# Own-key value products of a paged attention kernel: four 32-row matmuls into four PSUM banks in place of one block-diagonal matmul

## The chip, the cores and the metric

The kernel runs on one core of a Trainium2 chip. Times are device microseconds (us) of one execution of the whole kernel. The engines are PE (TensorE: matmuls and transposes; PEld is its weight loads), ACT (ScalarE), DVE (VectorE), POOL (GpSimd) and SP (SyncE, which issues DMAs). SBUF is the working memory of 128 partitions. PSUM is the memory that PE writes; it has 8 banks of 512 fp32 columns.

## The reference

Four layers are added one after another to x of shape (64, 32, 512). The one that the change touches is the third, attention over a paged key and value cache:

```python
q = rope(rmsnorm(einsum('bsd,ed->bse', x, Wq).reshape(64, 32, 32, 128), q_norm_w), pos)
k = rope(rmsnorm(einsum('bsd,ed->bse', x, Wk).reshape(64, 32, 8, 128), k_norm_w), pos)
v = einsum('bsd,ed->bse', x, Wv).reshape(64, 32, 8, 128)
k_all = concatenate([k_cache[block_table].reshape(64, 512, 8, 128), k], axis=1)   # 512 cached keys, 32 own keys
v_all = concatenate([v_cache[block_table].reshape(64, 512, 8, 128), v], axis=1)
scores = einsum('bqhd,bkhd->bhqk', q, repeat(k_all, 4)) / sqrt(128)               # 4 query heads share a key head
probs = softmax(where(valid, scores, -1e30), axis=-1)
o = einsum('bhqk,bkhd->bqhd', probs, repeat(v_all, 4)).reshape(64, 32, 4096)
x = x + einsum('bse,de->bsd', o, Wo)
```

## The kernel before

The kernel has stages, one after another: the first two layers, the projections to v, q and k, then attention with the first half of the output projection, then the second half and the fourth layer. Attention is the longest: its scores start at 726.4 us and the last unit's at 2188 us. The change lies in it alone.

Attention is cut into 512 units, one for each batch row (64) and key head (8). A unit holds 128 query rows: 4 query heads of 32 positions. It has 512 cached keys and 32 own keys, 544 in all. For each unit, in order:

- `split_k` (ACT L714, with the low part on DVE and POOL L281) and `split_q` (POOL L546, L548) make a high and a low part of keys and queries, four units ahead.
- `score` (PE L1209): six matmuls write 544 columns of scores into `scores[u % 2]`, one of two pairs of PSUM banks. It waits for `s_mx`, the maximum of the unit two before.
- `masked_max` (DVE L974) masks and writes them to SBUF with the row maximum; `exps` (ACT L720) takes the exponent with the row sum; `inverse` (DVE L980) and `normalise` (DVE L985, L986) divide. The 32 own columns go to a buffer `po_sb` that collects four units.
- `turn_p` (PE L1092): four transposes of the 512 cached columns into `pT[u % 2]`, one of two banks; ACT copies them to SBUF (L756, semaphore `s_evA`).
- `values` (PE L1236): four products of 128 keys with the turned probabilities, into a quarter of one bank `oP`. One bank collects four units, which are half of a batch row.

Every fourth unit the own keys are added for all four units at once. The 128x128 `po_sb` is transposed (L1220), which gives 32 rows for each of the four units; ACT copies each 32-row strip to its own 128 columns of `pTo_sb`, 128x512, which POOL has zeroed once (four instructions at L762, semaphore `s_evB`). One matmul of 128 rows and 512 columns, the block-diagonal product (L1245, `s_po`), then adds all four own contributions into `oP`. Then `out_heads` (ACT) copies `oP` out: for the first half of a batch row to `oT_hi` (L731, with `out_low`, DVE L992, for the low part), for the second to `o_st` (L735). fp32 products run as two passes: each matmul instruction of L1236 and L1245 stands twice in the trace.

Each engine runs its own list; step u (0 to 31, four batch rows) is written out by hand in `step`. PE's step u is: score of unit u+2, `turn_p` of unit u, some heads of the output projection of the last four batch rows (L1251, in steps 30, 31 and 0 to 4, by `WO_AT`), `values` of unit u-1. In a step with u % 4 == 0 `turn_p` comes last, behind the own product. ACT's step is: `split_k` of u+4, then in steps u % 4 == 0 `exps` of u+2 and `out_heads`, then the copy of unit u's turned probabilities, then `exps` of u+2 in the other steps. DVE's is: `inverse` of u+1, `masked_max` of u+2, `normalise` of u+1, `split_k` of u+4, and `out_low` in steps u % 8 == 4. POOL's is `split_q` of u+4, which waits for score u+2 (`s_qk`) because two buffers are used in turn, and in steps u % 8 from 2 to 5 a gather of cached values (L511) for a later batch row.

Of the kernel before, what the change touches and what calls it, by code (L numbers as in the profile page):

```python
# [35 lines left out]
P = 128  # L36
# [36 lines left out]
def build(nc, x, cond_row, id_row, bt_row, idx_pages, seq_tok, seq_all, w0, w3, wb, bias,  # L73
# [3 lines left out]
    with ctx:  # L77
# [106 lines left out]
        pTo_sb = inC(4 * P)  # L184
# [37 lines left out]
        S = [ctx.enter_context(nc.psum_tensor(f"S{i}", [P, 1024], F32)) for i in range(2)]  # L222
        bank4 = [ctx.enter_context(nc.psum_tensor(f"bank{i}", [P, 512], F32)) for i in range(4, 8)]
        bank = [S[0][:, 0:512], S[0][:, 512:1024], S[1][:, 0:512], S[1][:, 512:1024]] + [b[:, :] for b in bank4]
        pT, oP, yP = bank[4:6], bank[6], bank[7]
        S0 = 512 - 9 * PSIZE
        scores = [S[i][:, S0:S0 + KW] for i in range(2)]
# [254 lines left out]
        def _(pool):  # L482
# [91 lines left out]
            pool.wait_ge(s_tq, QKB * NT)  # L574
            nc.gpsimd.memset(pTo_sb, 0.0).then_inc(s_ones, 1)
# [17 lines left out]
        def _(act):  # L593
# [129 lines left out]
            def out_heads(g, u):  # L723
# [3 lines left out]
                if q % 2 == 0:  # L727
                    if q == 0:
                        ge(act, s_wo, g)
                    b = q // 2  # L730
                    nc.scalar.copy(oT_hi.rearrange("p (r n) -> p r n", n=P)[:, :, b * C:(b + 1) * C],  # L731
                                   oP.rearrange("p (r s) -> p r s", s=C)).then_inc(s_ohi, 1)
                else:
                    ge(act, s_ostst, g * (16 * BT) + 16 * (q // 2))
                    nc.scalar.copy(o_st, oP).then_inc(s_ost, 1)  # L735
# [46 lines left out]
            for u in range(ROT):  # L782
                if u == 3:
                    act.wait_ge(s_ones, 6)
# [8 lines left out]
            for u in range(ROT, UG):  # L793
                step(NT - 1, u)
            out_heads(NT - 1, UG)
# [23 lines left out]
        def _(dve):  # L819
# [148 lines left out]
            def masked_max(n, u, b):  # L968

                if u % HK == 0:  # L970
# [4 lines left out]
                    out=p_sb[u % 4], in0=scores[u % 2], in1=mask[u // HK % 2][:], scale=-SCALE, scalar=3e38,  # L975
# [12 lines left out]
            def out_low(g, b):  # L988
# [3 lines left out]
                nc.vector.tensor_tensor(oT_lo.rearrange("p (r n) -> p r n", n=P)[:, :, at], oP.rearrange("p (r s) -> p r s", s=C),  # L992
                                        oT_hi.rearrange("p (r n) -> p r n", n=P)[:, :, at].bitcast(F32), ALU.subtract)\
                    .then_inc(s_oev, 1)
# [94 lines left out]
        def _(pe):  # L1089
# [111 lines left out]
            def score(n, u):  # L1201
# [3 lines left out]
                ge(pe, s_mx, n - 1)  # L1205
                halves = (slice(0, 9 * PSIZE), slice(9 * PSIZE, KW))
                for m, (q, k) in enumerate(((q_hi, k_hi), (q_hi, k_lo), (q_lo, k_hi))):
                    for at in halves:
                        last = nc.tensor.matmul(scores[u % 2][:, at], q[u % 2], k[u % 2][:, at],  # L1209
# [3 lines left out]
            def turn_p(g, u):  # L1213
                n = g * UG + u
                pe.wait_ge(s_p, n + 1)
                ge(pe, s_evA, n - 1)
                transposes(pT[u % 2], p_sb[u % 4]).then_inc(s_ta, 1)
                if u % 4 == 3:
                    pe.wait_ge(s_evA, n)
                    nc.tensor.transpose(pT[0][:, 0:P], po_sb[u // 4 % 2], ident[:]).then_inc(s_tb, 1)  # L1220

            def values(g, u):
# [12 lines left out]
                for m in range(4):  # L1235
                    last = nc.tensor.matmul(oP[:, j * P:(j + 1) * P], v_sb[b][:, m, u % HK * D:(u % HK + 1) * D],  # L1236
                                            pT_sb[u % 2][:, m * P:(m + 1) * P],
# [144 lines left out]
```

## Time and profile before

| what | value |
|---|---|
| time, three runs | 2405.97, 2406.7, 2408.63 us (median 2406.7) |
| span of the profiled execution | 2408.5 us |
| PE busy | 2319.6 us, 96% of the span |
| PEld, DVE, ACT, POOL busy | 83%, 73%, 68%, 59% |
| mean granted TensorE clock | 0.994 of full speed |
| own product L1245 | 256 passes, 594 ns each (median) |
| evictions L762 | 512, 257 ns each (median) |

The span is from the first to the last instruction of the profiled execution; its device time is not listed apart from the three runs, and the span lies at their upper end. PE's matmuls are pipelined, so that a pass of 128 columns stands with some 275 ns though the next one starts about 110 ns later: a busy PE is not yet a full PE.

### The profile page before, as it was taken

What the parts mean: (1) busy time and instruction counts of PE and PEld (TensorE: products, weight loads), DVE (VectorE), ACT (ScalarE), POOL (GpSimd) and SP (SyncE); (2) the same over time, 40 slices, a digit from 0 to 9 for tenths busy, and PEclk for the clock granted to TensorE, in tenths of its full rate; (3) what the DMA queues carried; (4) which work ended last, traced back from release to release, by engine and by line L of the source; (5) the groups of instructions that cost most, each with busy time, mean ns of one, the idle gap of its engine ahead of it and who ended that gap; (6) DMA issues with size and microseconds to landing.
All of it is one profiled execution on the core that took longest, in us unless ns stands there. A gap on an engine that the chain in (4) does not pass through costs nothing.

```text
span 2408.5 us, 57141 instructions
## 1 busy us (share of the span) xinstructions
PE 2319.6 (96%) x14624; PEld 2006.1 (83%) x14624; DVE 1763.3 (73%) x5422; ACT 1629.7 (68%) x4605; POOL 1411.4 (59%) x2250
## 2 busy tenths in 40 slices
PE   8999999999998899999999999999999999998999
PEld 5778888888887788888888888888888888887777
DVE  3435777777778887887887887887887887886332
ACT  4324666666667887887887887887877877876221
POOL 1003444444447787887877877877877877872000
PEclk9999999999998999999999999999999999999999
DMA  4335333333348677876867867767767767775332
GB/s 162 95 110 165 98 101 102 117 98 101 101 120 265 207 239 221 257 231 220 262 226 226 260 226 229 255 223 236 251 223 234 251 219 241 248 220 191 109 131 100
DMA packets 347958, 455.94 MB, mean 189 GB/s; under 512 B 34506, under 2 KB 280842, under 8 KB 343695
## 3 DMA queue, kind: packets, MB, share of 16 engines
q1 hardware_dynamic: 308398, 315.83, 41.6%
q0 software_dynamic: 36864, 134.23, 17.0%
q10 hardware_dynamic: 2528, 4.29, 0.5%
q14 instruction: 141, 1.15, 0.2%
q8 instruction: 27, 0.44, 0.1%
HBM read 374.53 MB, written 79.69 MB: 189 GB/s over the span
## 4 chain that ended last, share of the span: by engine, by line
PE 65%; POOL 15%; issue 10%; ACT 6%; DVE 2%; DMA 1%; POOLq 0%; ACTq 0%; SPq 0%; DVEq 0%
PE S L1168 22%; PE bank L1236 8%; PE S L1251 7%; PE S L1209 7%; PE bank L1251 7%; PE bank L1092 7%; POOL k_lo L281 5%; POOL q_hi L546 4%; POOL regK L511 4%; POOL q_lo L548 3%; PE S L1122 2%; ACT regC L720 2%; PE bank L1245 2%; ACT regC L762 1%; ACT regC L756 1%
## 5 line engine op out<-in xcount | busy, mean ns | idle before, releaser
L1236 PE MATMUL bank<-regC,regK 128*128 128x128 f32 x4096 | 548.7, 277 | 31.9 <-DVE oT_lo L992 24.4
L1236 PEld LDWEIGHTS bank<-regC,regK 128*128 128x128 f32 x4096 | 507.4, 192 | 56.8 <-DVE oT_lo L992 36.0
L974 DVE CUSTOM_DVE_ANT_0 regC<-S,mask 128x544 f32<-128x544 f32 x512 | 367.8, 718 | 143.9 <-issue 139.1
L714 ACT CAST k_hi<-regK 128x544 fp32r<-128x544 f32 x512 | 330.4, 645 | 183.6 <-PE S L1209 165.2
L1092 PE MATMUL bank<-ident,regC 128*128 128x128 f32 x2688 | 409.3, 275 | 12.7 <-DVE regC L986 9.1
L720 ACT ACTIVATE regC<-regC,nmx 128x544 f32<-128x544 f32 x512 | 384.7, 751 | 44.7 <-DVE nmx L974 31.8
L1092 PEld LDWEIGHTS bank<-ident,regC 128*128 128x128 f32 x2688 | 320.8, 140 | 110.4 <-issue 66.9
L531 POOL TENSOR_TENSOR regC<-regC 128x256 f32<-128x256 f32 x320 | 244.4, 785 | 277.9 <-DVE regC L943 277.9
L546 POOL TENSOR_TENSOR q_hi<-regC,ones 128x128 fp32r<-128x128 f32 x512 | 262.5, 513 | 223.5 <-PE S L1209 219.8
L943 DVE SCALAR_TENSOR_TENSOR regC<-S,rstd,regK 128x128 f32<-128x128 f32 x1280 | 345.9, 343 | 16.7
L281 POOL TENSOR_TENSOR k_lo<-regK,k_hi 128x192 fp32r<-128x192 f32 x512 | 342.3, 669 | 12.6 <-ACT k_hi L714 12.6
L281 DVE TENSOR_TENSOR k_lo<-regK,k_hi 128x352 fp32r<-128x352 f32 x512 | 336.2, 657 | 2.9 <-ACT k_hi L714 2.9
L986 DVE TENSOR_SCALAR regC<-regC,rinv 128x512 f32<-128x512 f32 x512 | 329.0, 643 | 0.0
L1168 PE MATMUL S<-w_hi,x2T_hi 128*128 128x512 f32 x768 | 316.2, 412 | 1.2 <-ACT regC L665 1.2
L756 ACT COPY regC<-bank 128x512 f32<-128x512 f32 x512 | 299.6, 585 | 2.8 <-PE bank L1092 2.8
L1168 PE MATMUL S<-w_hi,x2T_lo 128*128 128x512 f32 x768 | 301.1, 392 | 0.0
L548 POOL TENSOR_TENSOR q_lo<-regC,q_hi 128x128 fp32r<-128x128 f32 x512 | 277.2, 541 | 40.1
L1168 PE MATMUL S<-w_lo,x2T_hi 128*128 128x512 f32 x768 | 300.5, 391 | 0.0
L511 POOL DMA_INDIRECT regK<-v_cache,idx x256 | 270.4, 1056 | 39.5 <-issue 17.9
L677 ACT ACTIVATE regC<-S 128x128 f32<-128x128 f32 x640 | 168.5, 278 | 184.0 <-PE S L1168 172.4
L1209 PE MATMUL S<-k_hi,q_hi 128*128 128x288 f32 (+1 forms) x1024 | 256.5, 332 | 20.9 <-POOL k_lo L281 10.8
L1209 PE MATMUL S<-k_hi,q_lo 128*128 128x288 f32 (+1 forms) x1024 | 213.2, 290 | 0.0
(124 smaller groups left out, 3934.9 us busy)
## 6 DMA issues: line engine op xcount, KB each, us to landing
regK<-kT_cache SPq DMA_DIRECT2D x1024, 128.0 KB
qkT_d<-regC SPq DMA_DIRECT2D x160, 256.0 KB, 2.3
regC<-qkT_d SPq DMA_DIRECT2D x64, 512.0 KB
oT_d<-regC SPq DMA_DIRECT2D x64, 256.0 KB
regK<-oT_d SPq DMA_DIRECT2D x16, 1024.0 KB, 5.5
regC<-wqk SPq DMA_DIRECT2D x10, 1024.0 KB, 5.4
v_d<-regC SPq DMA_DIRECT2D x32, 256.0 KB, 2.3
regK<-qkT_d SPq DMA_DIRECT2D x64, 128.0 KB
```

Source lines behind the costliest of these rows:

```text
L281: return engine.tensor_tensor(lo, k_sb[b][:, slots, h, :], hi.bitcast(F32), ALU.subtract)
L511: nc.gpsimd.indirect_dma_start(out=v_sb[par][:, m, :], out_offset=None, in_=v_cache, in_offset=bass.IndirectOffsetOnAxis(ap=idx[k][:, m:m ...
L546: nc.gpsimd.tensor_tensor(q_hi[u % 2], q, ones[:], ALU.mult).then_inc(s_qhi, 1)
L548: nc.gpsimd.tensor_tensor(q_lo[u % 2], q, q_hi[u % 2].bitcast(F32), ALU.subtract)
L720: nc.scalar.activation(p, p, ACT.Exp, bias=nmx[:, u % 4:u % 4 + 1], scale=-1.0, accum_out=rs[:, u % 4:u % 4 + 1]).then_inc(s_exp, 1)
L943: last = nc.vector.scalar_tensor_tensor(out=dst[t % 2][:, h, :], in0=bank[t % 4][:, h * D:(h + 1) * D], scalar=rstd[:, t % 4, h:h + 1], in ...
L974: nc.vector.tensor_tensor_reduce(out=p_sb[u % 4], in0=scores[u % 2], in1=mask[u // HK % 2][:], scale=-SCALE, scalar=3e38, op0=ALU.add, op1 ...
L1092: last = nc.tensor.transpose(dst[:, c * P:(c + 1) * P], src[:, c * P:(c + 1) * P], ident[:])
L1168: last = nc.tensor.matmul(bank[t % 4], a[:, c, rows], w[k][:, cols], start=(c == 0 and m == 0), stop=(c == HC - 1 and m == 2))
L1209: last = nc.tensor.matmul(scores[u % 2][:, at], q[u % 2], k[u % 2][:, at], start=(m == 0), stop=(m == 2))
L1236: last = nc.tensor.matmul(oP[:, j * P:(j + 1) * P], v_sb[b][:, m, u % HK * D:(u % HK + 1) * D], pT_sb[u % 2][:, m * P:(m + 1) * P], start= ...
L1251: done = nc.tensor.matmul(dst, o[a][:, rows], w[c][:, cols], start=(first and m == 0), stop=(last and m == 2))
```

## The change

The own-key product becomes four matmuls of 32 rows, one for each unit of the four: rows r*32 to r*32+31 of `vo_sb` and of the turned own probabilities, into a PSUM bank of its own for each unit, in columns 0 to 127. `oP` therefore takes four banks, and a unit's cached-value products go to its bank. `pTo_sb` is 128x128 and is filled by one ACT copy in place of four; the zeroing by POOL goes. To free the banks, `scores` and `pT` have one buffer in place of two: `score` waits for the maximum of the unit just before, and `turn_p` for the copy of the unit just before. The own probabilities are transposed into the same single `pT`, so this moves (`turn_own`, `own_turned`): from behind `turn_p` in step u % 4 == 3 to the head of the next step, on PE and on ACT, behind the copy of that unit. `out_heads` and `out_low` read from four banks.

```diff
-        S = [ctx.enter_context(nc.psum_tensor(f"S{i}", [P, 1024], F32)) for i in range(2)]
...
-        pT, oP, yP = bank[4:6], bank[6], bank[7]
+        S = ctx.enter_context(nc.psum_tensor("S", [P, 1024], F32))
+        oP = ctx.enter_context(nc.psum_tensor("oP", [P, 2048], F32))
...
+        pT, yP = bank[6], bank[7]
...
+        o_heads = oP[:, :].rearrange("p (j q r s) -> p j q r s", j=4, q=4, s=C)[:, :, 0, :, :]
...
-            pool.wait_ge(s_tq, QKB * NT)
-            nc.gpsimd.memset(pTo_sb, 0.0).then_inc(s_ones, 1)
...
+            def own_turned(g, u):
+                act.wait_ge(s_tb, g * HK + u // 4)
+                ge(act, s_po, g * HK + (u // 4 - 1))
+                nc.scalar.copy(pTo_sb, pT[:, 0:P]).then_inc(s_evB, 1)
...
             def step(g, u):
                 n = g * UG + u
                 fixed = isinstance(n, int)
+                if u % 4 == 0 and not (fixed and n == 0):
+                    own_turned(g, u)
...
-                nc.scalar.copy(pT_sb[u % 2], pT[u % 2]).then_inc(s_evA, 1)
-                if u % 4 == 3:
-                    act.wait_ge(s_tb, g * HK + (u // 4 + 1))
-                    ge(act, s_po, g * HK + u // 4)
-                    for r in range(4):
-                        rows = slice(r * C, (r + 1) * C)
-                        last = nc.scalar.copy(pTo_sb[rows, r * P:(r + 1) * P], pT[0][rows, 0:P])
-                    last.then_inc(s_evB, 1)
+                nc.scalar.copy(pT_sb[u % 2], pT).then_inc(s_evA, 1)
...
-                ge(pe, s_mx, n - 1)
+                ge(pe, s_mx, n)
...
             def turn_p(g, u):
                 n = g * UG + u
                 pe.wait_ge(s_p, n + 1)
-                ge(pe, s_evA, n - 1)
-                transposes(pT[u % 2], p_sb[u % 4]).then_inc(s_ta, 1)
-                if u % 4 == 3:
-                    pe.wait_ge(s_evA, n)
-                    nc.tensor.transpose(pT[0][:, 0:P], po_sb[u // 4 % 2], ident[:]).then_inc(s_tb, 1)
+                if u % 4:
+                    ge(pe, s_evA, n)
+                else:
+                    ge(pe, s_evB, g * HK + u // 4)
+                transposes(pT, p_sb[u % 4]).then_inc(s_ta, 1)
+
+            def turn_own(g, u):
+                pe.wait_ge(s_evA, g * UG + u)
+                nc.tensor.transpose(pT[:, 0:P], po_sb[(u - 4) // 4 % 2], ident[:]).then_inc(s_tb, 1)
...
-                    nc.tensor.matmul(oP, vo_sb[b][:, at:at + D], pTo_sb, start=False, stop=True).then_inc(s_po, 1)
+                    for r in range(4):
+                        rows = slice(r * C, (r + 1) * C)
+                        last = nc.tensor.matmul(oP[:, r * 512:r * 512 + P], vo_sb[b][rows, at:at + D], pTo_sb[rows, :],
+                                                start=False, stop=True)
+                    last.then_inc(s_po, 1)
...
             def step(g, u, before):
                 n = g * UG + u
                 fixed = isinstance(n, int)
+                if u % 4 == 0 and not (fixed and n == 0):
+                    turn_own(g, u)
                 if not (fixed and n + 2 >= NU):
                     score(n + 2, u + 2)
```

## Rows read from the trace of the kernel before

**Rows 1.** Busy time by engine in stretches: start and end, length, then each engine.

```profile
1560.80:1651.90 91.10, 87.92 (x652) 79.79 (x650) 75.70 (x233) 73.05 (x169) 71.65 (x116) 1.00 0.73 237
...
1502.50:1517.90 15.40, 14.37 (x115) 13.25 (x114) 14.71 (x45) 13.67 (x34) 13.51 (x22) 1.00 0.63 206
```

**Rows 2.** Timeline, PE: start, length, line, operation, tiles, count, [idle before].

```profile
1496.88 0.50 PE L1209 MATMUL S<-k_hi,q_hi 128*128 128x288 f32 x2
...
1498.62 1.02 PE L1245 MATMUL bank<-regC,regK 128*128 128x512 f32 x2
...
1499.48 0.60 PE L1092 MATMUL bank<-ident,regC 128*128 128x128 f32 x4
...
1501.64 1.13 PE L1236 MATMUL bank<-regC,regK 128*128 128x128 f32 x8 [0.37 <-ACT regC L756]
...
1502.53 0.50 PE L1209 MATMUL S<-k_hi,q_hi 128*128 128x288 f32 x2
...
1517.92 0.49 PE L1209 MATMUL S<-k_hi,q_hi 128*128 128x288 f32 x2 [0.63 <-issue]
...
1521.70 0.60 PE L1092 MATMUL bank<-ident,regC 128*128 128x128 f32 x4
...
1552.85 1.16 PE L1236 MATMUL bank<-regC,regK 128*128 128x128 f32 x8 [0.49 <-DVE oT_lo L992]
...
1566.00 0.60 PE L1092 MATMUL bank<-ident,regC 128*128 128x128 f32 x4
```

**Rows 3.** Timeline, POOL: first and last of 20 instructions; the 19 later ones wait for no PE.

```profile
1503.60 0.46 POOL L546 TENSOR_TENSOR q_hi<-regC,ones 128x128 fp32r<-128x128 f32 x1 [0.82 <-PE S L1209]
...
1517.06 0.77 POOL L281 TENSOR_TENSOR k_lo<-regK,k_hi 128x192 fp32r<-128x192 f32 x1
```

**Rows 4.** Timeline, PE, in the first stage: a switch of the array's shape.

```profile
72.00 0.60 PE L1092 MATMUL bank<-ident,regK 128*128 128x128 f32 x4
...
72.53 1.09 PE L1114 MATMUL bank<-regK 128*64 128x128 f32 x8
...
73.54 0.50 PE L1122 MATMUL S<-wb_hi,x1T_hi 128*128 128x512 f32 x1
...
73.88 0.40 PE L1122 MATMUL S<-wb_lo,x1T_hi 128*128 128x512 f32 x1
```

**Rows 5.** Timeline, ACT.

```profile
1496.75 1.06 ACT L762 COPY regC<-bank 32x128 f32<-32x128 f32 x4
...
1499.56 0.75 ACT L720 ACTIVATE regC<-regC,nmx 128x544 f32<-128x544 f32 x1 [0.34 <-DVE nmx L974]
...
1500.43 0.59 ACT L735 COPY regC<-bank 128x512 f32<-128x512 f32 x1
...
1500.91 0.59 ACT L756 COPY regC<-bank 128x512 f32<-128x512 f32 x1
...
1519.73 0.75 ACT L720 ACTIVATE regC<-regC,nmx 128x544 f32<-128x544 f32 x1
...
1520.77 0.59 ACT L735 COPY regC<-bank 128x512 f32<-128x512 f32 x1 [0.20 <-PE bank L1245]
...
1521.26 0.59 ACT L756 COPY regC<-bank 128x512 f32<-128x512 f32 x1
...
1565.57 0.59 ACT L756 COPY regC<-bank 128x512 f32<-128x512 f32 x1
```

**Rows 6.** Timeline, DVE.

```profile
1496.41 0.71 DVE L974 CUSTOM_DVE_ANT_0 regC<-S,mask 128x544 f32<-128x544 f32 x1
...
1498.71 0.16 DVE L980 RECIPROCAL rinv<-rs 128x1 f32<-128x1 f32 x1 [0.22 <-ACT regC L720]
...
1498.80 0.72 DVE L974 CUSTOM_DVE_ANT_0 regC<-S,mask 128x544 f32<-128x544 f32 x1
...
1518.97 0.72 DVE L974 CUSTOM_DVE_ANT_0 regC<-S,mask 128x544 f32<-128x544 f32 x1
...
1549.77 0.16 DVE L980 RECIPROCAL rinv<-rs 128x1 f32<-128x1 f32 x1 [0.31 <-ACT regC L720]
```

More of the change, by code:

```diff
@@ L219, in build @@
         hold = sb("hold", [P, 4])
-        S = [ctx.enter_context(nc.psum_tensor(f"S{i}", [P, 1024], F32)) for i in range(2)]
-        bank4 = [ctx.enter_context(nc.psum_tensor(f"bank{i}", [P, 512], F32)) for i in range(4, 8)]
-        bank = [S[0][:, 0:512], S[0][:, 512:1024], S[1][:, 0:512], S[1][:, 512:1024]] + [b[:, :] for b in bank4]
-        pT, oP, yP = bank[4:6], bank[6], bank[7]
+        S = ctx.enter_context(nc.psum_tensor("S", [P, 1024], F32))
+        oP = ctx.enter_context(nc.psum_tensor("oP", [P, 2048], F32))
+        bank2 = [ctx.enter_context(nc.psum_tensor(f"bank{i}", [P, 512], F32)) for i in range(6, 8)]
+        bank = [S[:, 0:512], S[:, 512:1024]] + [oP[:, i * 512:(i + 1) * 512] for i in range(4)] + [b[:, :] for b in bank2]
+        pT, yP = bank[6], bank[7]
         S0 = 512 - 9 * PSIZE
-        scores = [S[i][:, S0:S0 + KW] for i in range(2)]
+        scores = S[:, S0:S0 + KW]
+        o_heads = oP[:, :].rearrange("p (j q r s) -> p j q r s", j=4, q=4, s=C)[:, :, 0, :, :]
         s_ids, s_const, s_late = sem("s_ids"), sem("s_const"), sem("s_late")
@@ L974, in masked_max @@
                 nc.vector.tensor_tensor_reduce(
-                    out=p_sb[u % 4], in0=scores[u % 2], in1=mask[u // HK % 2][:], scale=-SCALE, scalar=3e38,
+                    out=p_sb[u % 4], in0=scores, in1=mask[u // HK % 2][:], scale=-SCALE, scalar=3e38,
                     op0=ALU.add, op1=ALU.min, accum_out=nmx[:, u % 4:u % 4 + 1]).then_inc(s_mx, 1)
@@ L991, in out_low @@
                 at = slice(b * C, (b + 1) * C)
-                nc.vector.tensor_tensor(oT_lo.rearrange("p (r n) -> p r n", n=P)[:, :, at], oP.rearrange("p (r s) -> p r s", s=C),
-                                        oT_hi.rearrange("p (r n) -> p r n", n=P)[:, :, at].bitcast(F32), ALU.subtract)\
-                    .then_inc(s_oev, 1)
+                lo, hi = (o.rearrange("p (j r n) -> p j r n", j=4, n=P)[:, :, :, at] for o in (oT_lo, oT_hi))
+                nc.vector.tensor_tensor(lo, o_heads, hi.bitcast(F32), ALU.subtract).then_inc(s_oev, 1)
             def residual(g):
@@ L1208, in score @@
                     for at in halves:
-                        last = nc.tensor.matmul(scores[u % 2][:, at], q[u % 2], k[u % 2][:, at],
+                        last = nc.tensor.matmul(scores[:, at], q[u % 2], k[u % 2][:, at],
                                                 start=(m == 0), stop=(m == 2))
@@ L1235, in values @@
                 for m in range(4):
-                    last = nc.tensor.matmul(oP[:, j * P:(j + 1) * P], v_sb[b][:, m, u % HK * D:(u % HK + 1) * D],
-                                            pT_sb[u % 2][:, m * P:(m + 1) * P],
-                                            start=(j == 0 and m == 0), stop=False)
+                    last = nc.tensor.matmul(oP[:, j * 512:j * 512 + P], v_sb[b][:, m, u % HK * D:(u % HK + 1) * D],
+                                            pT_sb[u % 2][:, m * P:(m + 1) * P], start=(m == 0), stop=False)
                 last.then_inc(s_pv, 1)
@@ L1301, in _ @@
                 step(NT - 1, u, None)
+            turn_own(NT - 1, UG)
             values(NT - 1, UG - 1)
```

11 lines of the change are left out of this document (5 added, 6 removed).

## The prediction, on record before the changed kernel ran

> **What bounds the kernel now.** I read the windows view first: over one block of 32 steps, 1560.80 to 1651.90 us, PE is busy 87.92 of 91.10 us at a granted clock of 1.00, and the other three work 72 to 76 us [rows 1]. So PE looks like the bound, and the clock plays no part. The second window corrects that: in 15.40 us PE works 14.37, DVE 14.71, ACT 13.67 and POOL 13.51 us [rows 1]. Outside the steps with the output projection four engines are almost full at once, and a stage like that is slowed by any new wait between two of them. The block is my unit of account: attention is 16 of them, and all but the first look alike in the timeline.
>
> The timelines show what holds PE in a block. The reader is to see three patterns.
>
> First, two stretches of a block are set by POOL. Score 12 starts at 1502.53 and score 18 at 1517.92 [rows 2], 15.39 us later. POOL begins its parts for unit 14 at 1503.60, just after score 12 ends, waits for PE no more, and ends the parts for unit 18 at 1517.06 + 0.77 = 1517.83 [rows 3], 0.09 us before score 18, where PE had idled 0.63 us [rows 2]. Four gathers make POOL's steps that long. Steps 18 to 23 repeat this. In these 12 steps PE waits for POOL at the end, whatever it saves inside, and a new wait of less than that idle time costs nothing either.
>
> Second, in steps u % 4 == 0 a chain runs from the own product over ACT: `out_heads`, then the copy of the turned unit, then `values`. In step 16 `out_heads` starts at 1520.77, released by the own product, and the copy runs from 1521.26 to 1521.85 [rows 5]; PE had begun the next unit's transposes at 1521.70 [rows 2], into the other bank.
>
> Third, in steps 8 and 28 the same chain starts late, since its exponent waits for a late maximum: 0.34 us at 1499.56 [rows 5]. That maximum waits behind a reciprocal that stood 0.22 us (0.31 us in step 28) for ACT [rows 6], which was late by its four evictions of 1.06 us [rows 5]. PE then idles 0.37 us for the copy, 0.49 us for `out_low` in step 28 [rows 2].
>
> **The change part by part.** *Own product.* Today it holds PE from 1498.62 to 1499.48, where the transposes start [rows 2]: 0.86 us. It becomes four products in two passes each, eight passes of 128 columns. Four passes of that width in a row take 0.60 us, eight 1.09 us [rows 4]; with some 0.27 us in the last one's tail, one starts 0.11 us after another. Eight in a row are 0.87 us, so the cut alone saves nothing; only products that run side by side in their own rows do. Two passes' time, 0.22 us, is the least. The two passes of one product share rows, and in program order only a product's second pass can lie beside the next one's first: 5 x 0.11 = 0.55 us. No row shows passes side by side.
>
> The array must also change its shape and change back. The nearest rows are the 64-column matmuls of the first stage: the first starts 0.53 us after the transposes' first, where four passes need 0.44 us; the way back is 73.54 - 72.53 = 1.01 us for eight passes that need 0.87 us, and 1.01 - 0.87 leaves 0.14 us, of which 0.05 is the eight passes' own slow start, while the first pass behind them lasts 0.50 us and the second 0.40 [rows 4]. That is about 0.09 + 0.05 going and 0.09 + 0.05 coming, where of the last 0.10 I count half since transposes follow here: 0.28 us. So the own product will hold PE between 0.22 + 0.28 = 0.50 and 0.87 + 0.28 = 1.15 us. I take the middle case, 0.55 + 0.28 = 0.83 us: the streaming of columns, not the loads, spaces the passes, so that rows of their own ought to overlap, but the shape's switch is in the trace and its gain is not. The direct saving is then 0.03 us in place of the 0.64 us that a quarter of the columns would suggest.
>
> The Trainium skill speaks for the change and against it. "TensorE: Matmul & The Clock Gate", Part 3, has matmuls in different row groups run at once and reports 3.07 times for four of 32 rows and 512 columns; as an estimate from that figure the passes would take 0.87 / 3.07 = 0.28 us and the block would come out near the lower bound below. "TensorEngine Tiling (Array Packing)", Key Properties, says that a change of tiling mode drains the engine; by this rule, the trace agrees, with 0.09 us at either end of the 64-column matmuls [rows 4]. No run here yet shows the first.
>
> *One buffer for the turned probabilities.* In the steps of the second pattern `turn_p` of the next unit must now wait for the copy. In step 16 that is back at 1521.85; PE restarted 0.14 us after such a copy in step 8 (the copy ends at 1500.91 + 0.59 = 1501.50 [rows 5], `values` starts at 1501.64 [rows 2]). So the transposes start at 1521.99 in place of 1521.70: 0.29 us late, and everything of PE behind them. In step 0 the copy ends at 1565.57 + 0.59 = 1566.16 [rows 5] against 1566.00 [rows 2]: 0.30 us. There are four such steps in a block, 0, 4, 16 and 24, each within 0.08 us of these; I take 0.29 us each. In steps 0 and 4 the chain starts at the own product's end, so that what this saves or loses comes off or on in full. In 16 and 24 a faster product helps little: the exponent started at 1519.73, `out_heads` follows an exponent after 0.87 us at best (1499.56 to 1500.43), that is at 1520.60, and today it starts at 1520.77 [rows 5]. At most 0.17 us comes off; a slower product counts in full.
>
> In step 8 the copy was late already, and there ACT's relief helps. The reciprocal's 0.22 us wait goes [rows 6], since the exponent no longer stands behind the four evictions; the maximum, and with it the chain, comes 0.22 us earlier, but `values` now has four transposes ahead of it, 0.44 us. Net 0.22 us later. In step 28 the wait that goes is 0.31 us [rows 6]: the copy is back 0.31 us earlier, today 0.29 us before `values` at 1552.85 [rows 2], so 0.60 us before; restart and transposes take 0.14 + 0.44 us. Net nothing. Steps 12 and 20 have the same form but lie in POOL's stretches.
>
> In other steps the copy follows its transposes at once and PE has `values` and a score to do before the next ones; there the wait costs nothing.
>
> *One buffer for scores.* `score` stands on PE ahead of `turn_p` and `values`, so a late maximum holds both, and POOL's and ACT's splits, which wait for the score. In step 7 score 10 started at 1496.88 [rows 2] while the maximum of unit 9 ran from 1496.41 to 1497.12 [rows 6]; it will start about 1497.22, with 0.1 us to restart: 0.34 us late. But its own maximum, which opens step 8's chain, starts only at 1498.58 by the paragraph above, and a score is read 1.05 us after its start (1517.92 [rows 2] to 1518.97 [rows 6]; here 1498.27), so this delay lies under DVE's work and is not counted again. Step 27 goes the same way, 11 and 19 lie in POOL's stretches, in the rest the maximum is done in time. `turn_own` at the head of these same steps waits for a copy that ends at about the same moment; the larger of the two waits counts, not both.
>
> *ACT and POOL.* Four evictions of 0.27 us become one; 0.79 us of ACT in four steps go, used above in steps 8 and 28. The 128-column copy costs ACT by its columns, as one of the four does. The zeroing and its wait occur once: nothing. Reading four banks in place of one should cost as now, 0.59 us [rows 5]; if not, it lies in the chain and adds to all of its steps.
>
> *The sum.* Steps 0, 4, 16, 24: 4 x (0.29 - 0.03) = 1.04; step 8: 0.22; step 28 and POOL's 12 steps: 0. That is 1.26 us a block and over 15 blocks 19 us. The first block, with no output projection and sixteen more casts on ACT, is left out; with ACT's relief it may give back 4 x 0.79 = 3 us. On the profiled span of 2408.5 us this makes 2427; on the runs' median of 2406.7, 1.8 us lower, 2426 us.
>
> By the bounds: at 0.50 us own product, 2 x (0.29 - 0.36) + 2 x (0.29 - 0.17) + 0.22 = 0.32 us a block, 5 us, 2412. At 1.15 us, 4 x 0.58 + 0.22 = 2.54 us a block, 38 us, 2445.
>
> **Rivals.** *Serial products.* The eight passes run one after another and the switch is paid: 2445 us. The trace speaks for it in that a 128-column pass takes its 0.11 us with full or half-width weights [rows 4].
>
> *Side by side and no price for the switch.* Own product 0.22 us: 2 x (0.29 - 0.64) + 2 x 0.12 + 0.22 = -0.24 us a block, -4 us, 2403 us, no change. The 0.09 us gaps of rows 4 speak against it. Even here the gain in steps 0 and 4 pays only for waits elsewhere.
>
> *ACT was the bound.* The other side: 0.79 us of ACT are freed in each group of four steps, and ACT works 13.67 of 15.40 us where it is tight [rows 1]. If half of it reached PE in the six groups outside POOL's stretches, through exponents that come earlier and a chain that no longer runs behind PE, that is 6 x 0.40 = 2.4 us against 1.26, -1.1 us a block, -17 us, 2390 us. It decides from 0.21 us a group. For it speaks the ACT wait behind the late maxima; against it that in steps 0, 4, 16 and 24 `out_heads` waits for PE, not for ACT.
>
> **How the numbers follow.** My forecast, with an own product between the bounds and the waits as walked: 0.52. Serial: 0.10. No price for the switch, or waits and savings that cancel: 0.20. ACT's relief: 0.18. A difference below 0.2%, some 5 us, can't be told from none here. Slower is the first two, 0.62; same 0.20; faster 0.18. The range reaches from 2396, which leaves out about half of ACT's relief, to 2450, a little over the serial case.
>
> **What would show it.** The own product's eight passes from first start to the next transposes: 0.83 us, with gaps of 0.1 us at either end. PE's waits at `turn_p` in steps u % 4 == 1, released by the copy L756 of the unit before, some 0.4 us each; at `score` in steps 7 and 27, released by the maximum. Stretches between score 12 and 18 still 15.4 us, with POOL at work throughout. ACT busy some 100 us less over the kernel, from 512 evictions that become 128. I would be wrong if POOL's stretches shortened, if the copy came back before PE asks for it, or if the products held PE less than 0.4 us.

## The result, and the profile after

The changed kernel takes 2391.99 us (median of four runs, 2390.03 to 2394.14), the kernel before 2407.66 us in the same comparison: a ratio of 0.9935, with a 95% interval of 0.9921 to 0.9949. It is faster by 15.7 us, 0.65%, where 2426 us was forecast. The span is 2392.4 us, the mean granted clock 0.994 as before.

From the page of the changed kernel: busy time, and the shares by engine of the chain that ended last. POOL, which held 15% of the chain before, now holds 3%, and DVE 23%, which held 2%. ACT is busy 94.5 us less (1629.7 us before). (The new lines: score L1209, `values` L1241, own product L1252, `turn_own` L1225, its eviction L742, exponent L721, `out_heads` L732 and L736, copy of the turned unit L765, maximum L975.)

```profile
PE 2312.0 (97%) x15392; PEld 2010.2 (84%) x15392; DVE 1760.8 (74%) x5422; ACT 1535.2 (64%) x4221; POOL 1395.5 (58%) x2249
...
PE 48%; DVE 23%; issue 19%; ACT 5%; POOL 3%; DMA 1%; DVEq 0%; ACTq 0%; POOLq 0%; SPq 0%
```

Windows of the changed kernel over one block and over one of POOL's stretches, columns as in [rows 1]. The block is 90.00 us where it was 91.10, and the stretch, which the prediction held fixed, 15.25 where it was 15.40.

```profile
1552.60:1642.60 90.00, 87.33 (x698) 80.00 (x697) 75.68 (x233) 67.14 (x144) 70.69 (x117) 1.00 0.74 239
1585.00:1600.25 15.25, 14.47 (x121) 13.35 (x119) 14.55 (x46) 12.94 (x30) 13.20 (x22) 1.00 0.64 202
```

The changed kernel's timeline of PE at one own product, columns as in [rows 2], and then two more rows of the kernel before, which stand around its own product at 1498.62 and its transposes at 1499.48 [rows 2]. From its first start to the next transposes the new product takes 1512.55 - 1512.11 = 0.44 us (median 0.43), and `values` ahead of it takes 0.98 to reach it, 0.09 more than before (1498.62 - 1497.73 = 0.89). So it holds PE 0.53 us in place of 0.86.

```profile
1511.13 1.05 PE L1241 MATMUL oP<-regC,regK 128*128 128x128 f32 x8
1512.11 0.50 PE L1252 MATMUL oP<-regC,regK 32*128 32x128 f32 x8
1512.55 0.66 PE L1092 MATMUL bank<-ident,regC 128*128 128x128 f32 x4
1512.96 0.50 PE L1209 MATMUL S<-k_hi,q_hi 128*128 128x288 f32 x2
```

```profile
1497.73 1.05 PE L1236 MATMUL bank<-regC,regK 128*128 128x128 f32 x8
...
1499.83 0.50 PE L1209 MATMUL S<-k_hi,q_hi 128*128 128x288 f32 x2
```

The way back costs something too. The next score starts 0.41 us after the transposes, where it was 0.35 (1499.83 - 1499.48): in the changed kernel the second transpose starts 0.16 us after the first, before 0.11 (medians over all own products). With these 0.06 us the product's hold is 0.58 us, and it saves 0.28.

Narrow windows of the same product, own-product instructions only: start and end, length, busy time of PE with the number of passes at work in it, the same for PEld. Four passes begin in one stretch of 0.04 us, nothing new begins for 0.18 us, and then the four second passes begin in 0.03 us. First passes run beside first passes, second beside second. Each round lasts some 0.21 us, about twice the 0.11 us that lie between passes of 128 rows and 128 columns; why isn't shown.

```profile
1512.10:1512.14 0.04, 0.03 (x4) 0.03 (x4) 1.00 1.10 359
1512.14:1512.32 0.18, 0.18 (x4) 0.18 (x8) 1.00 0.95 330
1512.32:1512.35 0.03, 0.03 (x8) 0.03 (x4) 1.00 0.95 341
```

ACT behind it: `out_heads` follows the exponent after 0.75 us, where 0.87 was the best before [rows 5].

```profile
1512.10 0.75 ACT L721 ACTIVATE regC<-regC,nmx 128x544 f32<-128x544 f32 x1
...
1512.85 0.57 ACT L736 COPY regC<-oP 128x512 f32<-128x512 f32 x1
1513.31 0.59 ACT L765 COPY regC<-bank 128x512 f32<-128x512 f32 x1
```

All of PE's waits in the changed kernel from 900 to 2065 us: line, releaser, us in total, times, longest. The second row is the new wait of the single `pT`, 0.29 us each on average, the size that the prediction gave it.

```profile
PE S L1209 <- POOL k_lo L284: 15.5, 26, 0.7
PE bank L1092 <- ACT regC L765: 15.0, 52, 0.3
```

The new wait for a score shows only in the timelines, since the engine is still inside an earlier instruction's modelled end. Here the score of step 8, on PE and on DVE: the residual of the last four rows (L999) puts the maximum back to 1578.99; its result is out at 1579.64 + 0.08 = 1579.72, the score starts at 1579.86.

```profile
1578.58 1.06 PE L1241 MATMUL oP<-regC,regK 128*128 128x128 f32 x8
1579.53 0.33 PE L1225 MATMUL bank<-ident,regC 128*128 128x128 f32 x1
1579.86 0.48 PE L1209 MATMUL S<-k_hi,q_hi 128*128 128x288 f32 x2
```

```profile
1578.31 0.68 DVE L999 TENSOR_TENSOR regC<-bank,regC 128x512 f32<-128x512 f32 x1
...
1578.99 0.71 DVE L975 CUSTOM_DVE_ANT_0 regC<-S,mask 128x544 f32<-128x544 f32 x1
1579.01 0.06 DVE L974 MEMSET hold<- 128x1 f32 x1
1579.64 0.08 DVE L975 DVE_READ_ACCUMULATOR2_ANT nmx<- 128x1 f32 x1
```

### The profile page after: what moved, and what is told of

It is laid out like the page before. It is cut to its first block, busy times and chain, and to the rows that moved or that the text cites. A ratio compares the mean times of both kernels' runs of the same rounds, so it can differ in the third digit from the quotient of the medians.

```text
span 2392.4 us, 58277 instructions
## 1 busy us (share of the span) xinstructions
PE 2312.0 (97%) x15392; PEld 2010.2 (84%) x15392; DVE 1760.8 (74%) x5422; ACT 1535.2 (64%) x4221; POOL 1395.5 (58%) x2249
## 4 chain that ended last, share of the span: by engine, by line
PE 48%; DVE 23%; issue 19%; ACT 5%; POOL 3%; DMA 1%; DVEq 0%; ACTq 0%; POOLq 0%; SPq 0%
PE S L1168 11%; PE oP L1168 11%; DVE regC L987 8%; PE S L1260 7%; DVE k_lo L284 7%; PE oP L1241 3%; PE oP L1092 3%; DVE regC L986 3%; PE S L1209 3%; PE bank L1092 2%; PE oP L1122 2%; ACT regC L721 2%; PE bank L1260 2%; DVE nmx L975 1%; DVE rinv L981 1%
## 5 line engine op out<-in xcount | busy, mean ns | idle before, releaser
L1241 PE MATMUL oP<-regC,regK 128*128 128x128 f32 x4096 | 541.2, 275 | 0.1
L1241 PEld LDWEIGHTS oP<-regC,regK 128*128 128x128 f32 x4096 | 507.2, 192 | 9.6 <-issue 0.3
L975 DVE CUSTOM_DVE_ANT_0 regC<-S,mask 128x544 f32<-128x544 f32 x512 | 368.1, 719 | 187.9 <-issue 185.7
L721 ACT ACTIVATE regC<-regC,nmx 128x544 f32<-128x544 f32 x512 | 384.9, 752 | 58.8 <-DVE nmx L975 49.8
L1092 PE MATMUL bank<-ident,regC 128*128 128x128 f32 x2048 | 321.1, 279 | 26.9 <-ACT regC L765 21.0
L765 ACT COPY regC<-bank 128x512 f32<-128x512 f32 x512 | 298.6, 583 | 23.7 <-PE bank L1092 19.3
L551 POOL TENSOR_TENSOR q_lo<-regC,q_hi 128x128 fp32r<-128x128 f32 x512 | 264.6, 517 | 40.1
L1092 PEld LDWEIGHTS bank<-ident,regC 128*128 128x128 f32 x2048 | 226.8, 140 | 71.8 <-issue 49.6
L1209 PE MATMUL S<-k_hi,q_hi 128*128 128x288 f32 (+1 forms) x1024 | 254.5, 330 | 26.9 <-POOL k_lo L284 20.5
L1209 PE MATMUL S<-k_hi,q_lo 128*128 128x288 f32 (+1 forms) x1024 | 212.9, 289 | 0.0
L1209 PE MATMUL S<-k_lo,q_hi 128*128 128x288 f32 (+1 forms) x1024 | 212.2, 289 | 0.0
L1209 PEld LDWEIGHTS S<-k_hi,q_hi 128*128 128x128 f32 x1024 | 155.2, 192 | 49.3 <-issue 42.8
L986 DVE TENSOR_SCALAR regC<-regC,rinv 128x32 f32<-128x32 f32 x512 | 183.8, 359 | 0.1
L944 DVE SCALAR_TENSOR_TENSOR regC<-oP,rstd,regK 128x128 f32<-128x128 f32 x640 | 173.1, 343 | 8.5
L944 DVE SCALAR_TENSOR_TENSOR regC<-S,rstd,regK 128x128 f32<-128x128 f32 x640 | 172.8, 343 | 8.2
```

Of the source, the lines that this page charges most:

```text
L721: nc.scalar.activation(p, p, ACT.Exp, bias=nmx[:, u % 4:u % 4 + 1], scale=-1.0, accum_out=rs[:, u % 4:u % 4 + 1]).then_inc(s_exp, 1)
L765: nc.scalar.copy(pT_sb[u % 2], pT).then_inc(s_evA, 1)
L944: last = nc.vector.scalar_tensor_tensor(out=dst[t % 2][:, h, :], in0=bank[t % 4][:, h * D:(h + 1) * D], scalar=rstd[:, t % 4, h:h + 1], in ...
L975: nc.vector.tensor_tensor_reduce(out=p_sb[u % 4], in0=scores, in1=mask[u // HK % 2][:], scale=-SCALE, scalar=3e38, op0=ALU.add, op1=ALU.mi ...
L1092: last = nc.tensor.transpose(dst[:, c * P:(c + 1) * P], src[:, c * P:(c + 1) * P], ident[:])
L1209: last = nc.tensor.matmul(scores[:, at], q[u % 2], k[u % 2][:, at], start=(m == 0), stop=(m == 2))
```

## The experiments

The change bundles three things: a shorter own product, one eviction in place of four, and the waits of single buffers. Each was run by itself and two of the pairs together (the third pair, the waits and a shorter product, is the changed kernel with four evictions), with four or five runs counted for a kernel (eleven for the move alone); differences are against the kernel before in the same comparison (2406.9 to 2408.25 us). Some of the expectations speak of two theories: by P the shorter hold of PE makes the gain, by A it is ACT's relief, the work that one eviction in place of four takes off ACT. This table, worked out from PE's timelines, is the base of what follows. It gives us between the starts of scores, median over blocks 3 to 15, by steps of the block; the total is the mean.

```
steps               0-5    6-9  10-15  16-17  18-23  24-25  26-29  30-31  total  kernel
before            22.73  10.00  15.40   5.02  15.58   5.05  10.21   7.05  91.04  2408
changed           22.58   9.81  15.25   5.02  15.40   5.05   9.83   7.04  90.04  2392
one eviction      22.73   9.56  15.25   5.03  15.44   5.05   9.67   7.06  89.78  2386
short product     22.06  10.01  15.39   4.78  15.52   4.79  10.14   7.05  89.74  2388
waits             23.27  10.32  15.47   5.35  15.61   5.39  10.32   7.05  92.64  2433
waits, one ev.    23.27  10.31  15.27   5.35  15.39   5.38   9.89   7.05  91.90  2420
short, one ev.    22.06   9.54  15.23   4.69  15.42   4.71   9.66   7.05  88.38  2366
changed, 4 ev.    22.59  10.24  15.40   5.16  15.53   5.19  10.24   7.04  91.51  2415
changed, full     23.32  10.35  15.29   5.38  15.41   5.42   9.93   7.04  92.00  2421
```

**One eviction alone.** The kernel before with a single eviction of 128 rows; three quarters of the own part then multiply zeros.

```diff
-                    for r in range(4):
-                        rows = slice(r * C, (r + 1) * C)
-                        last = nc.scalar.copy(pTo_sb[rows, r * P:(r + 1) * P], pT[0][rows, 0:P])
-                    last.then_inc(s_evB, 1)
+                    nc.scalar.copy(pTo_sb[:, 0:P], pT[0][:, 0:P]).then_inc(s_evB, 1)
```

> The kernel before with one 128x128 eviction in place of the four (the other columns of the block-diagonal operand keep their zeros, so the own part comes out wrong for three of the four units): ACT's relief alone, in the old place, with two buffers and the long product. Theory A: steps 8 and 28 lose their late maximum, 0.22 and 0.31 us or more a block, 8 to 13 us off: 2395 to 2400. Theory P: nothing, 2408 within 3 us.

Measured 2385.54 us, 0.9904 (0.9889 to 0.9919): -22.7 us, 6 us below the changed kernel and further than either theory went. ACT's relief is worth more than the whole change. By the table it lies in steps 6 to 9 (-0.44), 26 to 29 (-0.54), both of POOL's stretches (-0.15, -0.14), and in the first block (98.77 to 96.01 us); nothing in steps 0, 4, 16 and 24. Waits from 900 to 2065 us show how: in the kernel before, DVE's for the exponent and all of PE's, and then PE's only two in this kernel:

```profile
DVE rinv L980 <- ACT regC L720: 52.6, 104, 1.0
...
PE bank L1236 <- DVE oT_lo L992: 18.1, 38, 0.6
PE S L1209 <- POOL k_lo L281: 10.0, 13, 0.8
PE S L1209 <- issue: 8.2, 13, 0.6
PE bank L1236 <- ACT regC L756: 4.9, 13, 0.4
```

```profile
PE S L1206 <- issue: 14.2, 39, 0.6
PE S L1206 <- POOL k_lo L281: 10.1, 13, 0.8
```

The reciprocal stood for ACT's exponent 104 times, once in each group of four steps, and now has no row among DVE's waits; PE's 23.0 us of waits at `values` go too, and 6 us come back as waits for scores. In step 8 the group that the prediction priced reads as follows, first on ACT, then on DVE.

```profile
1484.31 0.27 ACT L760 COPY regC<-bank 128x128 f32<-128x128 f32 x1
1484.72 0.75 ACT L720 ACTIVATE regC<-regC,nmx 128x544 f32<-128x544 f32 x1
...
1486.81 0.75 ACT L720 ACTIVATE regC<-regC,nmx 128x544 f32<-128x544 f32 x1 [0.69 <-DVE nmx L971]
...
1487.56 0.57 ACT L735 COPY regC<-bank 128x512 f32<-128x512 f32 x1
```

```profile
1485.97 0.15 DVE L977 RECIPROCAL rinv<-rs 128x1 f32<-128x1 f32 x1
1486.05 0.72 DVE L971 CUSTOM_DVE_ANT_0 regC<-S,mask 128x544 f32<-128x544 f32 x1
```

The reciprocal starts without a wait and the maximum 1.61 us after its step's score (1484.44), where it was 1.92 (1498.80 - 1496.88 [rows 6, 2]); `out_heads` follows the exponent after 0.75 us. 0.31 + 0.12 = 0.43 is the 0.44 that the steps gain.

**Four evictions in the changed kernel.** The reverse.

```diff
-                nc.scalar.copy(pTo_sb, pT[:, 0:P]).then_inc(s_evB, 1)
+                for r in range(4):
+                    rows = slice(r * C, (r + 1) * C)
+                    last = nc.scalar.copy(pTo_sb[rows, :], pT[rows, 0:P])
+                last.then_inc(s_evB, 1)
```

> The changed kernel with the one 128x128 eviction of the turned own probabilities cut into four of 32 rows: ACT works some 0.79 us more in every fourth step, but in the new place, behind the exponent of unit 4k+1. Theory A in the form that the amount of ACT's work counts: +8 to +13 us, 2400 to 2405. Theory A in the form that the place counts (the exponent no longer stands behind the evictions): within 2 us of 2392. Theory P: within 2 us too.

Measured 2415.42 us, 1.0036 (1.0022 to 1.005), 23 us above the changed kernel, where the theories had 13 at most. Without ACT's relief the change makes the kernel slower.

**Full rows in the changed kernel.** The four products take all 128 rows, so that none can run beside another and the array keeps its shape (each unit's own part is mixed with the others').

```diff
-                        last = nc.tensor.matmul(oP[:, r * 512:r * 512 + P], vo_sb[b][rows, at:at + D], pTo_sb[rows, :],
+                        last = nc.tensor.matmul(oP[:, r * 512:r * 512 + P], vo_sb[b][:, at:at + D], pTo_sb[:, :],
```

> The changed kernel, but each of the four own products takes all 128 rows in place of its 32 (so each bank gets the own part of all four units, which changes the result): same buffers, one eviction, no change of the array's shape, eight passes one after another, so PE is held about 0.87 us in place of 0.52. Theory P (PE's shorter hold makes the gain): at least the steps 0 and 4 of each block lose 0.35 us each, and every other group outside POOL's stretches where PE sets the pace does too: +10 to +30 us over the changed kernel's 2392, 2402 to 2420. Theory A (ACT's relief and the eviction's new place make it, PE's hold is hidden behind the exponent's chain in the groups other than 0 and 4): +10 us at most, with nothing lost in steps 8, 16, 24 and 28.

Measured 2421.22 us, 1.0057 (1.0043 to 1.007), 29 us above the changed kernel. The product now takes 0.89 us from its first start to the transposes, 0.36 more than the 0.53 and 0.31 more than the 0.58 with the way back. By the table each of steps 0 and 4 loses some 0.36, 16 and 24 too, and steps 6 to 9 lose 0.54. So without the shorter hold, too, the change makes the kernel slower.

**The shorter product alone.** The kernel before with its product cut to 312 of 512 columns; the other own columns are left out.

```diff
-                    nc.tensor.matmul(oP, vo_sb[b][:, at:at + D], pTo_sb, start=False, stop=True).then_inc(s_po, 1)
+                    nc.tensor.matmul(oP[:, 0:312], vo_sb[b][:, at:at + D], pTo_sb[:, 0:312], start=False, stop=True).then_inc(s_po, 1)
```

> The kernel before with its own product cut to 312 of 512 columns (the rest of the own part is left out of the output), so that it holds PE some 0.52 us in place of 0.86, as in the changed kernel; four evictions and double buffers stay. The price of a shorter product by itself. The prediction's walk: 0.34 us in steps 0 and 4, at most 0.17 in 16 and 24, nothing elsewhere: 1.02 us a block, -15 us, 2393 us. If it counts in full in all four: 1.36 us, -20 us, 2388 us. Rival: outside steps 0 and 4 other work ends the waits: 0.68 us, -10 us, 2398 us.

Measured 2387.99 us, 0.992 (0.9906 to 0.9934): -20.1 us. This timeline of PE shows the hold of 0.52 us, and transposes of 0.60 us as before: 0.06 us less in all than the changed kernel's product, so that this run prices the gain somewhat too high.

```profile
1508.15 0.69 PE L1245 MATMUL bank<-regC,regK 128*128 128x312 f32 x2
1508.67 0.60 PE L1092 MATMUL bank<-ident,regC 128*128 128x128 f32 x4
```

Steps 0 to 5 win the 0.33 us twice (in the changed kernel step 0 falls by 0.29); 16 and 24 win 0.24 and 0.26, more than the 0.17 that the prediction allowed.

**The waits alone.** The kernel before, its buffers kept, waiting as if it had one of each.

```diff
-                ge(pe, s_mx, n - 1)
+                ge(pe, s_mx, n)
...
-                ge(pe, s_evA, n - 1)
+                ge(pe, s_evA, n)
```

> The kernel before, with its two score buffers and its two buffers for turned units, but waiting as if there were one of each; the own product, its transpose and its four evictions stay. This is the price of the single buffers alone. The prediction's walk, with the product at 0.86 us and without ACT's relief: 0.29 us in steps 0, 4, 16 and 24, 0.44 in step 8, 0.29 in step 28, nothing for the score: 1.89 us a block, +28 us, 2436 us. By the runs so far, if the parts add up (the changed kernel with full-row products is +13, one eviction alone -23): +36 us, 2444 us, with the wait for the score to be seen in steps 6 and 7. Rival: only the wait for the score costs anything (0.46 us a block, as in the changed kernel), +7 us, 2415 us.

Measured 2432.87 us, 1.0107 (1.0092 to 1.0123): +24.8 us, nearest to the prediction's walk (2436). Steps 16 and 24 lose 0.33 and 0.34, steps 0 to 5 0.54, as walked (0.29 each); steps 6 to 9 lose 0.32 (0.44 by the walk) and 26 to 29 0.11 (0.29).

**Waits and one eviction.** Both edits in one kernel.

> The kernel before, waiting as if it had single buffers, with one eviction in place of four (three quarters of the own part of the output are left out); the product as before. If the two prices add up, +25 for the waits and -23 for the eviction: 2410 us. Rival: the waits take back part of the relief, as the changed kernel with full-row products (2421 us, its product 0.03 us longer) suggests: 2419 us, with the loss in steps 6 to 9.

Measured 2419.82 us, 1.005 (1.0036 to 1.0063): +12.9 us, the rival. The relief is worth 12 us here, not 23: steps 6 to 9 stay at 10.31 us, since the score of step 8 now waits for the late maximum itself (in one block of this kernel's timelines the maximum's result is out at 1592.89, the score starts at 1593.03; the profile names POOL for this wait, whose part for that unit ended at 1591.18). The 29 us between this and the changed kernel are the shorter product's: more than the 20 it is worth alone, because it wins 0.50 us in steps 6 to 9. The moved transpose adds little here, since the changed kernel with full rows, which has it, lies level with this one (2421 us).

**Short product and one eviction.** The two gains without the waits.

> The kernel before with double buffers, its own product cut to 312 columns and one eviction in place of four (so most of the own part of the output is left out): the changed kernel's two gains without its waits. If they add up, -20 and -23: 2365 us, and the changed kernel's single buffers cost it 27 us. Rival: the relieved ACT and the shorter product work on the same waits, in steps 16 and 24: 2375 us.

Measured 2365.79 us, 0.9826 (0.9812 to 0.9839): -41.1 us against -42.8 if they add up. They do; in steps 16 and 24 the product now wins 0.33 and 0.34. The changed kernel stands 25 us above this one: that is what its waits cost it, with the move and the 0.06 us of the way back.

**The move alone.** The kernel before with the own transpose and the four evictions moved to the head of the next step, into the same buffers as before. These are lines of PE's part.

```diff
-                if u % 4 == 3:
-                    pe.wait_ge(s_evA, n)
-                    nc.tensor.transpose(pT[0][:, 0:P], po_sb[u // 4 % 2], ident[:]).then_inc(s_tb, 1)
...
+                if u % 4 == 0 and not (fixed and n == 0):
+                    turn_own(g, u)
```

> The kernel before with the own probabilities' transpose and its four evictions moved to the head of the next step, as the changed kernel has them; two buffers, block-diagonal product and four evictions stay. Theory A in the form that the place counts: 8 to 13 us off, 2395 to 2400, nearly as far as the changed kernel. Theory A by amount, and theory P: within 3 us of 2408.

Measured 2403.17 us, 0.998 (0.9971 to 0.9989): -5.1 us. The move is a small gain, half of it in steps 28 and 29 (5.79 to 5.63 us); by the place of the evictions, theory A expected 8 to 13.

**Zeros in the own values.** With double buffers kept, one eviction is enough if the other operand holds the zeros: four blocks of own values, each zero outside its own 32 rows, in one set of blocks. The product stays at 128 rows and 512 columns in all. These are the new lines of the product; the loads and the zeroing of the blocks are left out here.

```diff
+                    for r in range(4):
+                        last = nc.tensor.matmul(oP[:, r * P:(r + 1) * P], vo_bd[r][:, at:at + D], pTo_sb,
+                                                start=False, stop=(r == 3))
+                    last.then_inc(s_po, 1)
```

> The kernel before with both its double buffers and its one bank, but one eviction of the turned own probabilities: the zeros move from the probabilities to the own values, which lie in four blocks, each zero outside its own 32 rows (one set of blocks, loaded a batch ahead behind the last product that reads it). The own product is four matmuls over all 128 rows, 128 columns each, as many columns in all as before. If ACT's relief is what the eviction cut gave, the time is that of the kernel before with one eviction, 2385 us, below both kernels. Rival: four products with a weight load each hold PE some 0.1 us longer, which counts in steps 0, 4, 16 and 24: 0.4 us a block, 2391 us. Rival: the own values, now loaded into one set, come late: over 2395 us, with a wait of PE for their semaphore in steps u % 8 == 4.

Measured 2390.1 us, 0.9919 (0.9906 to 0.9933): level with the changed kernel, without its row tiles and banks. The four products hold PE 0.03 us longer than one did (0.89 for 0.86); 0.30 us a block is lost in steps 8 and 9 against one eviction alone.

**Mask and residual moved, in the changed kernel.** Two pieces of DVE's work ahead of the late maxima go to other steps.

```diff
-                if u % HK == 3 and not (fixed and n + HK >= NU):
+                if u % HK == 1 and not (fixed and n + HK >= NU):
                     make_mask(g * BT + (u // HK + 1), (u // HK + 1) % 2)
...
-                if before is not None and u == 6:
+                if before is not None and u == 9:
                     residual(before)
```

> The changed kernel with two of DVE's pieces of work moved: the mask for the next batch from step u % 8 == 3 to u % 8 == 1, the residual from step 6 to step 9. If those two pieces make the maxima late on which the score of steps 6 and 7 and of 26 and 27 waits, these steps fall from 4.62 and 4.61 us back to the 4.35 and 4.42 us of the kernel before: 0.46 us a block, -7 us, 2385 us. Rival: the maxima are late by DVE's other work or by ACT, and the steps stay: 2392 us. Rival: the moved pieces make other maxima late: over 2392 us.

Measured 2378.39 us, 0.9879 (0.9864 to 0.9894), 14 us below the changed kernel. Half was as expected: steps 6, 7 and 26, 27 fall by 0.12 and 0.11 us, not by the whole 0.46 for the two. The larger part, 0.49 us a block, came in POOL's stretches, which no theory here had (more on them at the end of the next section).

**The same moves with zeros in the own values.**

> The padded version (one bank, double buffers, one eviction, zeros in the own values) with the mask and the residual moved as in the run before. In the changed kernel the two moves took 14 us; 0.23 us a block of it lay at the score waits of steps 6, 7, 26 and 27, which the double-buffered score doesn't have, 0.17 in step 8 and 0.49 in POOL's stretches. If the latter parts come here too: 0.66 us a block, -10 us, 2380 us. Rival: the moves help only where a score waits for a maximum: 2390 us, as without them.

Measured 2378.31 us, 0.9874 (0.9858 to 0.9889): -11 us against the unmoved one, each against its own kernel before. So the moves help beyond the score's wait.

**Less for POOL.** On top of the two moves in the changed kernel, DVE takes 12 of 17 pages of the low parts (`LOW = 12`, was 11).

> The changed kernel with the mask and the residual moved, and 12 in place of 11 of the 17 pages' low parts of the keys on DVE, so that POOL casts 160 in place of 192 columns of each unit. PE still waits for POOL at the end of both of a block's stretches with gathers, at most 0.7 us. If POOL sets these stretches, its six parts of some 0.68 us shrink by a sixth each, 0.11 us, 0.6 us a stretch, as much as the wait: up to 1.2 us a block, -18 us, 2360 us; half of it if PE's own work stops the gain: 2369 us. Rival: DVE, with 32 columns more in every unit, makes maxima late: 2378 us or above.

Measured 2370.52 us, 0.9841 (0.9827 to 0.9854), the fastest of those that leave nothing out: 36 us below the kernel before, and the lower of the two gains expected. PE's waits for POOL, 15.5 us in the changed kernel and 15.7 with the two moves, halve:

```profile
PE S L1209 <- POOL k_lo L284: 7.7, 13, 0.6
PE bank L1092 <- ACT regC L765: 4.5, 22, 0.3
```

## Why the prediction was wrong

The forecast was +19 us and the measurement -16. Its own terms, against the parts measured alone: waits of the single buffers +28 (4 x 0.29 + 0.44 + 0.29 = 1.89 us over 15 blocks), measured +25; ACT's relief -8 (0.22 + 0.31 us, and some 3 in the first block that the sum left out), measured -23; the product -2 (4 x 0.03), measured -20. The measured parts sum to -18, the whole is -16. So the waits were sized nearly right, and two terms failed. The parts don't add up in every pair, though: waits and one eviction together take +13, where their sum is +2.

*The own product.* The step that failed is "I take the middle case, 0.55 + 0.28 = 0.83 us". The hold is 0.58 us with the way back. The reason given for the middle value, that only a product's second pass can lie beside the next one's first, is refuted by the narrow windows: all four first passes run side by side, then all four second passes, in about 0.21 us each. The switch, priced at 0.28 us, costs 0.09 at the entry and 0.06 on the way back. The lower bound, 0.50, comes near the measured hold, but by luck: it took 0.22 us for the passes, which take 0.43, and 0.28 for the switch, which takes 0.15. Put into the prediction's own walk, a saving of 0.28 us gives 2 x (0.29 - 0.28) + 2 x (0.29 - 0.17) + 0.22 = 0.48 us a block, some 2414 us: this alone would have taken off most of the forecast's loss, but not made it a gain. The Trainium skill's "TensorE: Matmul & The Clock Gate", Part 3, says that matmuls in different row groups run at once; here the trace agrees. Its 3.07 times is for 512 columns; at 128, against full rows, it is 0.89 / 0.43 = 2.1 from first start to the transposes.

*ACT's relief.* The step that failed is "0.79 us of ACT in four steps go, used above in steps 8 and 28". Three things were missed there. `out_heads` follows an exponent 0.12 us sooner with one eviction; 0.87 "at best" was a property of the kernel before. With it the chain in steps 16 and 24 can win 0.17 + 0.12 = 0.29 us, and they won 0.33 each. POOL's stretches were taken as fixed and fell by 0.15 and 0.18 us, which the prediction had named as a sign of being wrong. And the relief in steps 8 and 28 was netted against the transposes ahead of `values`. In the changed kernel steps 26 to 29 win 0.38 us (forecast: nothing), and nearly as much without the shorter product (0.32, waits and one eviction). Steps 6 to 9 win 0.19 (forecast: lose 0.22), but only both parts together do it: with the waits they stand at 10.31 us with one eviction alone, at 10.24 with the shorter product alone, at 9.81 with both.

*What held.* The wait at `turn_p` is 0.29 us on average. Steps 0, 4, 16 and 24 lose 0.32, 0.22, 0.33 and 0.34 us to it alone. In the changed kernel they get some 0.33 back, 0.28 at the product and the rest because that wait is shorter, so that three of them end where they were and step 4 gains 0.11. The wait for a score exists where it was placed, behind DVE's maximum of steps 7 and 27 (the score that waits, which the prediction counts to step 7, is PE's of step 8), but it wasn't hidden: steps 6, 7 and 26, 27 grow by 0.27 and 0.19 us. ACT is busy 94.5 us less (forecast: some 100).

*The rivals.* "ACT was the bound", 2390 us at a chance of 0.18, came nearest in time, and ACT's relief indeed decides the sign: with four evictions the changed kernel takes 2415 us. But so does the product: with full rows it takes 2421. The rival's working isn't what happened: half of the relief in six groups was 2.4 us a block, and the relief alone gave 1.26 us, part of it in POOL's stretches, where that rival had excluded any. The side that it was set against, the product, was wrong by nearly as much. Serial products, 2445 us, were excluded by the narrow windows; full rows, 2421 us, show that even then the time would have been lower, by ACT's relief.

*POOL's stretches.* PE's wait for POOL at their end stays (0.53 us, was 0.63 [rows 2]), and POOL is busy 13.20 us in place of 13.51 [rows 1]. The traces show more, over steps 10 to 15 of blocks 3 to 15. From the first to the last of POOL's 20 instructions it takes 14.07 us in place of 14.21, and its idle time between them stays at 1.06: the instructions themselves became shorter. How long one takes depends on what DVE does meanwhile. A low part of the queries (`split_q`, L548 before, L551 now) takes 0.47 us on average where no DVE TENSOR_TENSOR, such as the low part of the keys, runs beside it, and up to 0.68 where one does. Before, three of the five in a stretch lay beside one, now two, and the five take 2.54 us in place of 2.87; the high parts give back 0.19 us (2.70 for 2.51), and the other instructions stay within 0.02. With the mask and the residual moved, it is the low parts of the keys in steps 18 to 23: one of five lies beside such an instruction in place of two, and the five take 3.16 us in place of 3.43. So POOL's stretches shorten because its instructions stand differently to DVE's. That is read from the traces, and no run varied it by itself.

*Open.* Why `out_heads` follows an exponent sooner with one eviction isn't shown, nor why the reciprocal's wait of 0.22 us gave the maximum of step 8 0.31.

## What to carry to other kernels

When a change bundles a gain with a cost and a side effect, price the side effect as its own term, from the grouped waits over the whole stage: the reciprocal's 104 waits for ACT (52.6 us) stood in one row, while two rows of a timeline gave 0.22 and 0.31 us. If that term is the larger one, look for an edit that brings it alone: one eviction with zeros moved into the other operand equalled the whole change. And a stretch that one engine sets is not fixed; its instructions shorten when its neighbours' work moves.

## What the runs showed of the hardware

- Four fp32 products of 32 rows and 128 columns, each in its own rows and bank: the first passes begin within 0.04 us, the second passes some 0.21 us later within 0.03 us; the four hold PE 0.58 us with the entry and the way back, where four of 128 rows take 0.89 us.
- Entering that shape from 128-row matmuls costs 0.09 us (0.98 for 0.89 us); leaving it for 128-row transposes costs 0.06 us (the four transposes take 0.66 for 0.60 us).
- An ACT copy of 128 columns takes 0.25 to 0.27 us for 128 rows and 0.26 us for 32 rows (1.06 us for four [rows 5]).
- Where it doesn't wait for the own product, ACT's `out_heads` starts 0.87 us after its exponent's start in the kernels with four evictions of the turned own probabilities and 0.75 us in those with one; the exponent itself stays at 0.75 us.
- A low part of the queries on POOL (128x128) takes 0.47 us on average with no DVE TENSOR_TENSOR beside it and up to 0.68 us with one; a low part of the keys (128x192) 0.60 us, and up to 0.88 us.
